# Attention's score loop: the copy of turned probabilities ahead of the exponentials, the reciprocal between the two score passes

### Which function is being tuned?

```
q, k, v = x @ Wq + bq, x @ Wk, x @ Wv            # 625 x 512
for each head h:
    s = q_h @ k_h.T / sqrt(64) + log_counts      # 625 x 625; log_counts: how often an edge occurs
    p = exp(s - max(s)) / sum(exp(s - max(s)))   # by row
    p = p * edged                                # rows without an edge give zero
    attended_h = p @ v_h
x = batch_norm(x + attended @ Wo + bo) ...
```

### What was edited?

On ScalarE the copy of item n-2 comes ahead of the exponentials of item n. On VectorE the reciprocal of item n-1 comes between the two passes of item n, and no longer after its negated maximum.

```diff
-                    for e in range(2):
+                for e in range(2):
+                    if n < ITEMS:
                         dve.tensor_tensor_reduce(halves(ring[n % RING][:, e, :]), PS[0:P, 2 * e:2 * e + 2, 0:HALF],
                                                  halves(C[:, m, :]), 1.0, -3e38, ALU.add, ALU.max, top[:, n, e:e + 1]
                                                  ).then_inc(S["scored"], 1)
+                    if e == 0 and 1 <= n <= ITEMS:
+                        dve.wait_ge(S["probs"], 2 * n)
+                        dve.reciprocal(inv[:, n - 1, :], total[:, n - 1, :]).then_inc(S["inv"], 1)
+                if n < ITEMS:
                     dve.wait_ge(S["scored"], 2 * n + 2)
                     dve.tensor_scalar(ntop[:, n, :], top[:, n, :], -1.0, None, ALU.mult).then_inc(S["ntop"], 1)
-                if 1 <= n <= ITEMS:
-                    dve.wait_ge(S["probs"], 2 * n)
-                    dve.reciprocal(inv[:, n - 1, :], total[:, n - 1, :]).then_inc(S["inv"], 1)
                 if n >= 2:
                     last_source_tile(n - 2)
...
             for n in range(ITEMS + 2):
                 if n >= 4 and (n - 4) % PAIRS == PAIRS - 1:
                     attended((n - 4) // PAIRS)
+                if n >= 2:
+
+                    source_tiles(n - 2)
                 if n < ITEMS:
                     act.wait_ge(S["ntop"], n + 1)
                     for e in range(2):
                         act.activation(ring[n % RING][:, e, :], ring[n % RING][:, e, :], ACT.Exp,
                                        bias=ntop[:, n, e:e + 1], scale=1.0, accum_out=total[:, n, e:e + 1]
                                        ).then_inc(S["probs"], 1)
-                if n >= 2:
-                    source_tiles(n - 2)
             attended(TILES - 1)
```

### What did one profiled run look like?

How to read it: one execution, slowest core, us unless ns; L and a number is a source line. 1 busy time by engine, 2 the same in 40 slices (tenths; PEclk the granted TensorE clock), 3 DMA queues, 4 the chain that set the end, 5 groups by cost and what they waited for, 6 DMA issues and landing times. The chain is left out here.

```text
span 1857.5 us, 21919 instructions
## 1 busy us (share of the span) xinstructions
PE 1683.4 (91%) x8782; PEld 1173.0 (63%) x8782; DVE 870.3 (47%) x1951; ACT 508.1 (27%) x878; POOL 323.2 (17%) x251
## 2 busy tenths in 40 slices
PE   5999997799999999998898789859999999998897
PEld 4766675644646546787765677548776465545784
DVE  6765568443456356643453345375641112376501
ACT  0220124441434323213362336232121111221320
POOL 0000000602304102322240224221200000222120
PEclk9999999899999998998999899959999989989899
DMA  4577675633003003403000200001203010202200
GB/s 146 215 272 275 263 272 203 183 149 119 23 1 115 0 1 92 141 1 108 1 1 1 91 1 2 0 23 52 91 17 125 0 58 0 86 0 97 81 11 28
DMA packets 44095, 155.34 MB, mean 84 GB/s; under 512 B 5826, under 2 KB 9210, under 8 KB 38636
## 3 DMA queue, kind: packets, MB, share of 16 engines
q1 hardware_dynamic: 42546, 152.35, 23.3%
q10 hardware_dynamic: 1448, 1.59, 0.2%
HBM read 141.86 MB, written 12.07 MB: 83 GB/s over the span
## 5 line engine op out<-in xcount | busy, mean ns | idle before, releaser
L437 PE MATMUL PS<-hot_src,hot_dst 125*125 125x447 bf16 (+4 forms) x1600 | 225.5, 301 | 19.0 <-DVE hot_src L268 19.0
L437 PEld LDWEIGHTS PS<-hot_src,hot_dst 125*125 125x125 bf16 x1600 | 185.4, 138 | 73.6 <-issue 20.6
L63 PE MATMUL PS<-part_w_high,part_x_high 128*128 128x512 f32 (+1 forms) x392 | 149.2, 381 | 4.3 <-DVE all_X L1368 2.3
L63 PE MATMUL PS<-part_w_low,part_x_high 128*128 128x512 f32 (+1 forms) x392 | 147.5, 376 | 0.0
L63 PE MATMUL PS<-part_w_high,part_x_low 128*128 128x512 f32 (+1 forms) x392 | 146.8, 374 | 0.0
L1449 POOL TENSOR_TENSOR part_w_low<-all_W,part_w_high 128x2048 fp32r<-128x2048 f32 x19 | 90.0, 4739 | 297.6 <-ACT part_w_high L1444 297.6
L63 PE MATMUL PS<-all_W,part_h_columns 128*125 128x512 f32 x240 | 108.2, 607 | 6.8 <-POOL part_h_columns L967 6.8
L848 POOL TENSOR_SCALAR part_hidden_columns<-all_XN 125x512 f32<-125x512 f32 x13 | 25.2, 1965 | 470.5 <-POOLq L2915 321.5
L63 PE MATMUL PS<-all_W,part_hidden_columns 128*125 128x512 f32 x240 | 105.0, 592 | 0.0
L266 DVE TENSOR_SCALAR hot_dst<-iota,ids 125x625 bf16<-125x625 f16 x160 | 61.0, 381 | 69.3 <-PE PS L437 69.2
L63 PEld LDWEIGHTS PS<-part_w_high,part_x_high 128*128 128x128 f32 x392 | 75.0, 191 | 19.3 <-issue 3.2
(11 more groups left out here) (408 smaller groups left out, 3098.7 us busy)
## 6 DMA issues: line engine op xcount, KB each, us to landing
all_W<-in_basis SPq DMA_DIRECT2D x32, 2048.0 KB, 8.2
all_W<-in_L_gnn_mw SPq DMA_DIRECT2D x6, 2048.0 KB, 12.1
all_W<-in_L_ffn_W_exp SPq DMA_DIRECT2D x8, 1024.0 KB, 5.6
all_W<-in_L_ffn_experts SPq DMA_DIRECT2D x8, 1024.0 KB, 5.7
all_W<-in_lora_fc SPq DMA_DIRECT2D x8, 1024.0 KB, 9.7
mixed_dram<-all_W SPq DMA_DIRECT2D x2, 2048.0 KB, 15.8
all_W<-mixed_dram SPq DMA_DIRECT2D x2, 2048.0 KB, 8.9
late<-in_L_gnn_cw SPq DMA_DIRECT2D x3, 1024.0 KB, 5.2
```

Source lines behind the costliest of these rows:

```text
L63: last = pe.matmul(out, lhsT, rhs, start=(n == 0), stop=(n == len(pairs) - 1))
L437: return pe.matmul(PS[0:P, bank, at:at + end - first], hot_dst[:, slot, m * P:(m + 1) * P], hot_src[:, slot, first:end], start=(c == first ...
```

### How long did it take before?

| what | value |
|---|---|
| median of 3 runs | 1855.73 us (1853.88 to 1856.9) |
| the profiled execution: its time, its span | 1859.47 us, 1857.5 us |
| busy over the span: TensorE, VectorE, ScalarE, GpSimd | 91%, 47%, 27%, 17% |
| first to last score pass (L1877), both layers and what lies between | 898.6 to 1163.7 us |
| busy in 920 to 936 us: TensorE, VectorE, ScalarE, GpSimd | 14.54, 7.85, 10.88, 6.90 of 16 us |
| granted TensorE clock in 920 to 936 us | 1.00 |
| weight loads of four turns on end (L2036) start at | 922.69, 926.77, 931.02, 935.11 us |

### What happened to the run time?

Run time went down by 1.0%.

The changed kernel takes 1836.96 us (median of 4 runs, 1835.17 to 1838.09), the kernel before 1854.86 us (median of 4, 1853.88 to 1856.9): a ratio of 0.990 with a 95% interval of 0.9886 to 0.9915, or 17.9 us less. The forecast counted from 1855.7 us, the median of three runs; a fourth put the kernel before 0.9 us lower.

The account below looks back on a forecast made before the run. TensorE's turn was held by ScalarE's copy behind the exponentials; after the change TensorE alone sets the pace. From 1855.7 us, 10 us in the items and 2 us at the layers' ends come off: 1844 us, range 1839 to 1851.

Parts of the forecast that it names:

- the first items of each layer: Score loop: the first items of each layer are held by the ramp and left out of the some 34 of 40 gaining.
- The main cause: TensorE's turn waits for ScalarE's copy, behind exponentials of 1.6 us, not for GpSimd's scaling, which ended 0.81 us before the turn.
- The pace after: Score loop: TensorE sets the pace by itself, 3.87 us an item, as where the turn followed the scores without a wait.
- The pace before: Score loop of the kernel before: one item takes 4.14 us, from 12.42 us for three turns.
- 10 us over 34 items: Score loop: about 0.3 us gained on some 34 of the 40 items, 10 us.
- The end of each layer: The last item's chain of scores, exponentials, reciprocal and scaling is shorter by about 1 us a layer, 2 us more.
- neither edit alone would be enough by much: Score loop: with one edit alone the gain stays small, since GpSimd at 930.21 would be the next release.
- What was feared: Reciprocal waits for delayed exponentials, holding VectorE's second pass and next scores by 0.3 us an item: 1868 us; slower: 0.03.
- 0.2 us had been put down: VectorE's second pass moves back 0.2 us, ending about half a microsecond before TensorE wants the banks.

### Why the prediction missed

The gain was forecast at 12 us and measured at 17.9 us. By the two profiles 3.9 us of the difference lie in the first items of each layer, which had been given nothing, and 1.9 us in the steady items, whose pace was mis-sized.

**The main cause was right.** The prediction said that TensorE's turn waits for ScalarE's copy, which stood behind the exponentials, and not for GpSimd. The gain comes mainly from that copy standing ahead of the exponentials. With the copy moved alone the kernel took 1838.41 us, 14.4 us less than the 1852.82 us beside it; with the reciprocal moved alone 1854.28 us, no difference. In the kernel before, the turn's weight load followed the end of the copy by 0.07 us, while GpSimd, which the profile names, had been done for 0.81 us. With the reciprocal alone GpSimd was done 1.87 us ahead and the turn still followed the copy by 0.07 us.

In the kernel before, two steady items on end always took 8.33 us together, 4.08 and 4.25 us in the first layer and 3.87 and 4.46 us in the second. Their path ran from an item's scores (925.20 us) through the two passes, the exponentials (928.36), the copy behind them (929.97 to 930.95), the turn (931.02) and the weighing (932.31) to the scores two items on (933.53):

```profile
925.20 1.32 PE L2024 MATMUL PS<-part_k_columns,part_q_columns 64*125 64x313 f32 x8
...
932.31 1.29 PE L2050 MATMUL PS<-art_probabilities_turned,all_XN 125*64 125x125 f32 x20
...
933.53 1.32 PE L2024 MATMUL PS<-part_k_columns,part_q_columns 64*125 64x313 f32 x8
```

**The pace after was mis-sized: 3.87 us forecast, 3.76 us measured.** The 3.87 us came from a pair of items in the trace before whose turn seemed to follow the scores without a wait. It did wait: the copy ended at 1124.91 us, 1.29 us after the scores began (1123.62), and the weight load came at 1124.98, while a turn that waits for nothing loads its weights 1.25 us after the scores begin, before the last products' records end. The gap of zero was one of the products; the weight load, which is what waits, had been held 0.1 us. The copy and the turn of that item, kernel before, second layer:

```profile
1123.93 0.98 ACT L1919 ACTIVATE art_probabilities_turned<-PS 125x1000 f32<-125x1000 f32 x1
1124.98 1.17 PEld L2036 LDWEIGHTS PS<-all_ident,all_V 125*125 125x125 f32 x10 [0.54 <-issue]
```

The pace before was also put a little low, at 4.14 us from three items of which two were short ones; half of 8.33 us is 4.17 us. So a steady item gained 0.40 us in place of 0.3. Over the 15 items of each layer that are surely steady this was 11.9 us, where 10 us over 34 items had been put down.

**The first items of each layer were given no gain; they gained 3.9 us in the profiles.** The prediction held that the ramp, the filling of the pipeline, sets their pace. At the full clock in both kernels, with turns of the unit matrix filling TensorE's first gaps, the four items from the first score product to the fifth took 14.27 us before and 12.81 us after, a gain of 1.46 us a layer or 2.9 us: the second item's turn already stood behind the copy. The remaining 1.0 us of the starts, with 0.6 us of the items behind them, is gone when the low clock is gone: the profile of before shows the 0.50 level at both starts, that of after at one. This last part belongs to the two executions compared and not surely to the change.

**The end of each layer was right in size, 2 us forecast and 2.05 us measured (12.77 against 11.74 and 11.75 us), but not by the way given.** The prediction had the last item's chain of scores, exponentials, reciprocal and scaling grow shorter. It grew longer: in the first layer from the last scores' start to the scaling's end 6.89 us before (975.19 to 982.08) and 7.26 us after (961.64 to 968.90), as the copy now delays the exponentials. The last rows of the kernel before:

```profile
979.97 0.98 ACT L1919 ACTIVATE art_probabilities_turned<-PS 125x1000 f32<-125x1000 f32 x1
...
980.36 1.72 POOL L1837 TENSOR_SCALAR part_scores<-part_scores,part_inverse_sum,edged 125x626 f32<-125x626 f32 x2 [0.16 <-DVE part_inverse_sum L1884]
981.02 1.17 PEld L2036 LDWEIGHTS PS<-all_ident,part_scores 125*125 125x125 f32 x10 [1.90 <-POOL part_scores L1837]
...
983.52 1.17 PEld L2036 LDWEIGHTS PS<-all_ident,part_scores 125*125 125x125 f32 x10 [0.17 <-issue]
```

and of the changed one:

```profile
967.18 1.72 POOL L1837 TENSOR_SCALAR part_scores<-part_scores,part_inverse_sum,edged 125x626 f32<-125x626 f32 x2 [1.46 <-DVE part_inverse_sum L1883]
...
968.95 1.17 PEld L2039 LDWEIGHTS PS<-all_ident,part_scores 125*125 125x125 f32 x10 [0.83 <-POOL part_scores L1837]
```

Before, the last turn but one followed the copy by 0.07 us (980.95 to 981.02), and the last came 1.44 us after its own scaling was done: the copy behind the last exponentials set the end here too. Only in the changed kernel does the scaling's chain set it, 0.05 us ahead of the last turn. With the copy moved alone the stretch took 12.00 us, with the reciprocal moved alone 12.90 us. That the size came out was luck.

**That neither edit alone would be enough by much was wrong.** The reason given for it also contradicted its own numbers: in the item looked at, GpSimd's end at 930.21 us lay ahead of the scores' end at 930.6. With the copy moved alone GpSimd did become the next release, but held only every second turn, and by 0.04 us: 56.74 us for 15 items against 56.43. In the loops at the full clock the reciprocal adds some 2.5 us to the copy's gain. The whole times don't resolve this: the kernel with the copy moved alone took 1.5 us more than the changed one, and their ranges overlap. The 2.5 us are worked out from 15 items (56.74 against 56.43), the end (12.00 against 11.75) and the start (13.52 against 12.81, the first layer of the copy alone, which ran at the full clock), twice.

**What was feared did not happen.** The other way named was that the reciprocal, waiting for exponentials that the copy delays, holds up VectorE's second pass and with it the next scores. In the steady items it never did: in the changed kernel the exponentials of the item before ended at 917.97 us and the reciprocal began at 918.60, right behind the first pass. The second pass moved back by 0.09 us, where 0.2 us had been put down. It did wait once at each start, for the third reciprocal, where the two passes lie 0.95 and 1.40 us apart.

What stays open is the share of the clock in the whole time. The added turns of the unit matrix removed the low level from every loop looked at, yet the kernel before took 1853.13 us with them and 1852.82 without (ratio 0.9998, 0.9988 to 1.0009), not the 3.5 us less (1.62 + 1.87) that the two low stretches of its profile cost. Either those are rarer than in the one execution profiled, or time appeared elsewhere. The granted clocks of the whole executions speak for the second: their mean was 0.944 over the nineteen runs of the kernel before and 0.947 over the ten with the turns. The two low stretches of the profile would lower it by 0.004, an estimate from the granted clocks of its stretches of 2 us. Where the time appeared stays open.

### What carries over to other kernels?

When a stage waits for several engines, set the end of each awaited instruction beside the stage's first weight load; the one that ended just ahead of it (0.07 us for ScalarE's copy and 0.04 to 0.05 us for GpSimd's scaling in these traces) is the release, whatever name stands in the bracket. Confirm it by moving that instruction alone, and look at what stands ahead of that instruction in its engine's order: a short copy that frees a bank belongs ahead of long work whose result is wanted later. An item taken as free of waits must be measured from weight load to weight load, and the same order must be priced at the start of a loop too, not in its middle alone.

### What did the runs show of the hardware?

- TensorE's granted clock fell to 0.50 (1.2 GHz) for some microseconds at the start of 5 of the 8 unfilled loops in the profiles (before: both layers; after and the copy alone: the second; the reciprocal alone: the first). Up to the fall TensorE did much the same in all eight: after a busy stretch, score products of 1.32 us with 1.65 to 1.71 us idle between them. The fall came as early as the second product (changed kernel, second layer) and as late as after the third (kernel before, second layer). With ten turns in each of the first two gaps it stayed at 1.00 in 4 of 4. The Trainium skill (TensorE: Matmul & The Clock Gate, What's actually happening) says that the clock is set by how busy TensorE has been of late; these rows agree with it, and show that the same gaps lead to the low level in some loops and not in others.
- Putting the reciprocal, a record of 0.16 us, between VectorE's two passes cost half of that: it starts with the read of the first pass's maximum (both at 918.60), the second pass starts at 918.68, and the two passes start 0.82 us apart (917.86 and 918.68) in place of 0.73 (926.57 and 927.30).
